# Routing, head 0, parts stores, expert gathers and the end of attention put in another order

## The edit

- The one-hot tables are laid out by half of the experts, so that each product reads 128 contiguous columns on both sides: 64 products of 128 by 128 in place of 256 of 32 by 32. The product's diagonal blocks are picked with a mask. The second one-hot factor is multiplied on DVE and no longer on POOL.
- Head 0's three parts are made by ACT and POOL and no longer by DVE alone. Its products come earlier on PE, and token numbers come ahead of its rotation on DVE.
- Every chunk of x plus xn has its own place in `expP`, so none waits for a store. POOL's queue stores `table`; the loads of expert 0 and the part stores 10 and 11 stand ahead of head 0's stores.
- Expert 0's rows are normalised and turned among the last thirds. The gather of expert e+2 is issued in round e (before: e+1, in round e, behind the scatter of e-1). The second product is taken up in halves, and the work before attention has two bank pairs.
- The loops over the middle rows of attention are written out on all engines.
- In the last group of attention the score tiles use five banks (before three), and the output tail works in quarters of a row, with the part of features 0 to 127 summed ahead.

```diff
     if last and g == NG - 1:
-        extra |= {25: ("turn", 0), 29: ("out", 0)}
+        extra |= {10: ("turn early",), 20: ("norm", 0), 23: ("turn", 0), 26: ("out half", 0), 27: ("out half", 1), 29: ("out early",)}
+        del extra[22]
...
-        base = flat[:, 2 * TPC * D:4 * TPC * D].rearrange("p (c t d) -> p c t d", c=2, t=TPC)
+        base = flat[:, :].rearrange("p (c t d) -> p c t d", c=NCH, t=TPC)
...
+            if last and g == NG - 1:
+                return (6, 7, *(SCORES[(g * TILES + n) % 3] for n in range(3)))[tile % 5]
...
-        tail_uses = [("norm", 1), ("turn", 1), ("out", 1)]
+        tail_uses = [(kind, a) for kind in ("norm late", "turn late", "out late") for a in range(2)]
+        TAIL_BANKS = (6, 7, 0, 1, 4, 5)
...
-            for c in range(NCH):
-                sp.wait_ge(s[f"x_in{c}"], 16)
-                sp.dma_start(tab_c[c, :, :, :], xs[:, c, :, :]).then_inc(s["tab_out"], 16)
-
             def store_base(c):
                 sp.wait_ge(s["base_done"], c + 1)
-                sp.dma_start(acc_c[c, :, :, :], base[:, c % 2, :, :]).then_inc(s[f"acc_out{c % 2}"], 16)
+                sp.dma_start(acc_c[c, :, :, :], base[:, c, :, :]).then_inc(s[f"acc_out{c % 2}"], 16)
...
-            for c in range(4):
+            for c in range(NCH):
                 store_base(c)
-            sp.wait_ge(s["wtok_done"], 4)
-            with nc.allow_non_contiguous_dma(reason="eight scores and two statistics of a token"):
-                sp.dma_start(table[:, D:ROW].rearrange("(t p) e -> p t e", p=P), wtok[:, :, :]).then_inc(s["wcol_out"], 16)
-            for c in range(4, NCH):
-                store_base(c)
-            for k in range(11):
+            for k in range(10):
+                store_parts(k)
+            sp.wait_ge(s["tok_ready"], 1)
+            load_expert(0, 0)
+            for k in range(10, 12):
                 store_parts(k)
             store_h0(0)
-            sp.wait_ge(s["tok_ready"], 1)
-            for c in range(2):
-                sp.wait_ge(s[f"acc_out{c}"], 16 * (NCH // 2))
-            load_expert(0, 0)
-            load_biases(0, 0)
             sp.wait_ge(s["tab_out"], 16 * NCH)
             for c in range(2):
                 sp.wait_ge(s[f"qk_out{c}"], 64)
             sp.wait_ge(s["h0_out"], 128)
             load_qk(0, 0)
-            for k in range(11, THIRDS):
+            for k in range(12, THIRDS):
...
+            tab_c = table[:, 0:D].rearrange("(c t p) d -> c p t d", p=P, t=TPC)
+            for c in range(NCH):
+                pool.wait_ge(s[f"x_in{c}"], 16)
+                nc.gpsimd.dma_start(tab_c[c, :, :, :], xs[:, c, :, :]).then_inc(s["tab_out"], 16)
...
-                nc.gpsimd.tensor_tensor(out=oh_hi[:, 1, :, :, es], in0=oh[:, :, :, es],
-                                        in1=ramp[:, 0:NT].unsqueeze(1).unsqueeze(3).broadcast_to([P, HI, NT, E // 2]),
-                                        op=ALU.mult).then_inc(s["hi_done_oh"], 1)
...
+            def head_rest(n):
+                pool.wait_ge(s["h0_hi"], n + 1)
+                nc.gpsimd.tensor_tensor(out=rot[:, 1, :], in0=rot[:, 0, :], in1=parts_h0[:, 0, :], op=ALU.subtract).then_inc(s["h0_rest"], 1)
+
+            def head_low(n):
+                pool.wait_ge(s["h0_mid"], n + 1)
+                nc.gpsimd.tensor_tensor(out=parts_h0[:, 2, :], in0=rot[:, 1, :], in1=parts_h0[:, 1, :], op=ALU.subtract).then_inc(s["h0_parts"], 1)
...
+            third_parts(11)
+            head_rest(0)
+            third_parts(12)
+            head_low(0)
+            third_parts(13)
+            head_rest(1)
+            third_parts(14)
+            head_low(1)
+            third_parts(15)
             gather(1)
...
-                if 1 <= e < E - 1:
-                    gather(e + 1)
+                if e + 2 < E:
+                    gather(e + 2)
...
                 act.wait_ge(s["scaled"], 1)
-                if c >= 2:
-                    act.wait_ge(s[f"acc_out{c % 2}"], c // 2 * 16)
+                act.wait_ge(s["turned"], NCH)
+                if c == 4:
+                    act.wait_ge(s["tl_ready"], 2)
+                if c == 5:
+                    act.wait_ge(s["st_ready"], 1)
+                    act.wait_ge(s["wtok_done"], 4)
                 for t in range(TPC):
-                    last = nc.scalar.activation(base[:, c % 2, t, :], xs[:, c, t, :], ACT.Identity, bias=shift_b[:, c, t:t + 1],
+                    last = nc.scalar.activation(base[:, c, t, :], xs[:, c, t, :], ACT.Identity, bias=shift_b[:, c, t:t + 1],
                                                 scale=scale_b[:, c, t:t + 1])
                 last.then_inc(s["base_done"], 1)
...
+            def head_high(n):
+                act.wait_ge(s["h0_done"], n + 1)
+                if n > 0:
+                    act.wait_ge(s["h0_out"], 128)
+                nc.scalar.activation(parts_h0[:, 0, :], rot[:, 0, :], ACT.Copy).then_inc(s["h0_hi"], 1)
+
+            def head_middle(n):
+                act.wait_ge(s["h0_rest"], n + 1)
+                nc.scalar.activation(parts_h0[:, 1, :], rot[:, 1, :], ACT.Copy).then_inc(s["h0_mid"], 1)
+
             for k in range(10, THIRDS):
                 high_parts(k)
                 middle_parts(k - 1)
+                if k == 12:
+                    head_high(0)
+                if k == 13:
+                    head_middle(0)
+                if k == 14:
+                    head_high(1)
+            head_middle(1)
...
-            with act.Fori(1, B - 1) as b:
+            for b in range(1, B - 1):
...
+            hif_h, lof_h = (v.rearrange("p t (h e) -> p h t e", h=2) for v in (hif, lof))
             for l in range(HI):
-                last = nc.vector.tensor_scalar(oh[:, l, :, :], hif, float(l), None, ALU.is_equal)
+                last = nc.vector.tensor_scalar(oh[:, :, :, l, :], hif_h, float(l * LO), None, ALU.is_equal)
             last.then_inc(s["oh_done"], 1)
             remainders(8)
-            dve.wait_ge(s["bo_ready"], 1)
-            dve.wait_ge(s["w_in"], 48)
-            nc.vector.tensor_tensor(out=b_o[:, :], in0=PS[:, 3, D:2 * D], in1=b_o[:, :], op=ALU.add).then_inc(s["bo_done"], 1)
+            for c in range(2):
+                dve.wait_ge(s[f"acc_out{c}"], 16 * (NCH // 2))
             for l in range(LO):
-                last = nc.vector.tensor_scalar(oh_lo[:, l, :, :], lof, float(l), None, ALU.is_equal)
+                last = nc.vector.tensor_scalar(oh_lo[:, :, :, l, :], lof_h, float(l), None, ALU.is_equal)
             last.then_inc(s["oh_done"], 1)
             remainders(9)
+            dve.wait_ge(s["oh_done"], 1)
+            for half in range(2):
+                nc.vector.tensor_tensor(out=oh_hi[:, half, :, 1, :, :].rearrange("p t l e -> p t (l e)"), in0=oh[:, half, :, :, :].rearrange("p t l e -> p t (l e)"),
+                                        in1=ramp[:, 0:NT].unsqueeze(2).broadcast_to([P, NT, HI * E // 2]), op=ALU.mult).then_inc(s["hi_done_oh"], 1)
+            remainders(10)
+            remainders(11)
+            dve.wait_ge(s["tok_ready"], 1)
+            chain(nc.vector.tensor_tensor(out=tok, in0=PS[:, 2, 0:E * 2 * HI].rearrange("p (h w e) -> p h w e", h=2, e=E // 2),
+                                          in1=own_expert.unsqueeze(1).unsqueeze(1).broadcast_to([P, 2, 2 * HI, E // 2]), op=ALU.mult))
+            nc.vector.scalar_tensor_tensor(out=token, in0=tok[:, :, HI:2 * HI, :], scalar=float(P), in1=tok[:, :, 0:HI, :],
+                                           op0=ALU.mult, op1=ALU.add).then_inc(s["tok_done"], 1)
+            dve.wait_ge(s["idx_ready"], 1)
+            nc.vector.tensor_copy(idx[:, :, :].rearrange("p (h e) l -> p h l e", h=2), PS[:, 2, 0:E * 4].rearrange("p (h l e) -> p h l e", h=2, l=4)).then_inc(s["idx_done"], 1)
+
...
-            remainders(10)
-            dve.wait_ge(s["tok_ready"], 1)
-            chain(nc.vector.tensor_copy(tok[0:LO, :, :, :].rearrange("p e w l -> p (e w l)"), PS[0:LO, 2, 0:E * 2 * HI]))
-            nc.vector.scalar_tensor_tensor(out=token[0:LO, :, :], in0=tok[0:LO, :, 1, :], scalar=float(P), in1=tok[0:LO, :, 0, :],
-                                           op0=ALU.mult, op1=ALU.add).then_inc(s["tok_done"], 1)
-            remainders(11)
-            dve.wait_ge(s["idx_ready"], 1)
-            nc.vector.tensor_copy(idx[:, :, :], PS[:, 2, 0:E * 4].rearrange("p (e l) -> p e l", e=E)).then_inc(s["idx_done"], 1)
+            remainders(12)
+            norm_rows(0, 0, 0)
+            remainders(13)
             rotate_head(1)
-            for k in range(12, THIRDS):
-                remainders(k)
+            remainders(14)
+            yT_out(0)
+            remainders(15)
...
-            fold_value_bias()
             half_third(19)
-            third(10)
             pe.wait_ge(s["bo_done"], 1)
             first_heads(0)
+            third(10)
+            third(11)
             pe.wait_ge(s["hi_part_done"], 1)
             pe.wait_ge(s["oh_done"], 2)
-            for e in range(E):
```

(101 more changed lines are left out.)

194 lines of the change are left out of this document (110 added, 84 removed).

## The computation

```python
xn = layernorm(x)
# attention, 16 heads of 16
ct_q, ct_kv = xn @ Wd_q + b, xn @ Wd_kv + b
query = heads(ct_q @ Wu_q + b) + heads(rope(ct_q @ Wq_r + b))
key = heads(ct_kv @ Wu_k + b) + heads(rope(xn @ Wk_r + b))
value = heads(ct_kv @ Wu_v + b)
attn = softmax(query @ key.T / sqrt(16 + 128 + 128)) @ value @ Wo + b
# experts, 8 of capacity 4096 / 8 = 512
scores = (tanh(xn @ gate.T) + 1) / 2
kept_w, idx = top_k(scores.T, 512)
y = layernorm(xn[idx]) * gamma + beta
o = (gelu(y @ fc1.T + b1) @ fc2.T + b2) * kept_w
out = x + attn + xn.at[idx].add(o)
```

## The kernel as it stood

| stretch, us | what runs | PE busy | DVE | ACT | POOL | granted clock |
|---|---|---|---|---|---|---|
| 50 to 82 | bisection with value tiles, base stores | 29.48 | 19.24 | 23.61 | 0.00 | 1.00 |
| 82 to 104 | bisection with thirds | 20.71 | 19.54 | 9.80 | 10.41 | 1.00 |
| 104 to 134 | positions, one-hots, head 0 | 23.91 | 27.98 | 13.81 | 16.54 | 0.89 |
| 134 to 149 | one-hot products | 15.00 | 9.46 | 1.06 | 2.14 | 0.56 |
| 149 to 200 | last thirds, head 0, stores, loads | 28.99 | 20.76 | 12.11 | 20.80 | 0.77 |
| 200 to 445 | experts | 237.56 | 85.56 | 46.45 | 83.99 | 0.99 |
| 445 to 640 | end of experts, attention row 0 | 189.08 | 156.88 | 128.60 | 12.64 | 0.98 |
| 640 to 830 | attention, looped rows | 185.71 | 154.66 | 129.57 | 7.10 | 1.00 |
| 1020 to 1204 | attention, last row without its last group | 179.52 | 148.54 | 124.79 | 6.42 | 1.00 |

### One profiled run, no edit

The page is one execution under the profiler, slowest core; times in us unless marked ns, Lnnn a source line. Parts: engine busy times, 40 slices in busy tenths (PEclk is TensorE's granted clock), DMA queues, the critical chain, the costliest instruction groups (busy, mean ns, idle before and its releaser), DMA issues.

```text
span 1269.3 us, 17560 instructions
## 1 busy us (share of the span) xinstructions
PE 1178.1 (93%) x6098; PEld 503.7 (40%) x6098; DVE 825.0 (65%) x1165; ACT 681.4 (54%) x1252; POOL 183.6 (14%) x132
## 2 busy tenths in 40 slices
PE   4998957999999999999999999989999999999987
PEld 4753623666666642222234323223332233422213
DVE  6479534333333368888887888877788888788701
ACT  3665122111111236767765677766577776577784
POOL 2215241344443210001000001000001000001000
PEclk9998787999999989999999999999999999999999
DMA  9264185377733110340330413311124113011000
GB/s 319 76 135 140 48 237 153 105 154 154 154 105 104 17 18 8 44 84 2 50 51 1 85 22 64 52 23 31 29 57 84 28 25 51 1 35 34 2 1 34
DMA packets 76139, 89.44 MB, mean 70 GB/s; under 512 B 13840, under 2 KB 60432, under 8 KB 75920
## 3 DMA queue, kind: packets, MB, share of 16 engines
q1 hardware_dynamic: 69904, 79.71, 28.1%
q0 software_dynamic: 6144, 8.56, 3.5%
HBM read 58.32 MB, written 29.52 MB: 69 GB/s over the span
## 4 chain that ended last, share of the span: by engine, by line
PE 76%; DVE 9%; issue 4%; POOL 4%; DMA 3%; ACT 3%; SPq 2%; DVEq 0%; ACTq 0%; POOLq 0%
PE PS L1349 19%; PE PS L1259 17%; PE PS L1382 16%; PE PS L1324 7%; PE PS L1308 3%; DVE marks L946 3%; POOL acc L583 2%; PE PS L1274 2%; PE PS L1159 2%; PE PS L1141 2%; PE PS L1265 1%; ACT expP L745 1%; DVE arena L989 1%; PE PS L1236 1%; DMA arena<-table,idx 1%
## 5 line engine op out<-in xcount | busy, mean ns | idle before, releaser
L946 DVE TENSOR_REDUCE marks<-PS 128x1 f32<-128x1024 f32 x512 | 605.1, 1219 | 188.3 <-PE PS L1259 108.4
L745 ACT ACTIVATE expP<-PS 128x512 f32<-128x512 f32 x1024 | 532.2, 602 | 263.4 <-PE PS L1382 260.4
L1349 PE MATMUL PS<-expP,Vg 128*17 128x512 f32 x2048 | 269.7, 599 | 0.1
L1382 PE MATMUL PS<-arena 99*128 99x512 bf16 x512 | 155.3, 380 | 6.8 <-ACT expP L745 6.2
L1259 PE MATMUL PS<-arena 96*128 96x512 bf16 x512 | 153.7, 381 | 5.9 <-DVE marks L946 5.9
L1382 PE MATMUL PS<-qkbuf 99*128 99x512 bf16 x512 | 157.6, 385 | 0.9 <-ACT expP L745 0.6
L1259 PE MATMUL PS<-qkbuf 96*128 96x512 bf16 x448 | 136.9, 387 | 12.1 <-DVE marks L946 4.6
L718 ACT ACTIVATE arena<-PS,arena 128x512 f32<-128x512 f32 x64 | 43.9, 687 | 188.0 <-PE PS L1308 188.0
L1308 PE MATMUL PS<-arena,expP 128*128 128x512 f32 x256 | 122.3, 600 | 1.6 <-DVE arena L996 1.6
L1324 PE MATMUL PS<-expP,arena 128*128 128x256 f32 x512 | 114.2, 379 | 0.0
L533 POOL COPY Vg<-V 128x544 f32 (+1 forms) x16 | 10.7, 710 | 644.4 <-PE PS L1349 644.4
(11 more groups left out here) (161 smaller groups left out, 823.5 us busy)
## 6 DMA issues: line engine op xcount, KB each, us to landing
expP<-fc SPq DMA_DIRECT2D x16, 1024.0 KB
qkbuf<-qk SPq DMA_DIRECT2D x96, 128.0 KB, 6.1
arena<-qk SPq DMA_DIRECT2D x96, 128.0 KB, 5.3
qk<-arena SPq DMA_DIRECT2D x16, 384.0 KB, 3.6
qk<-arena SPq DMA_DIRECT2D x16, 336.0 KB, 3.0
qkbuf<-x SPq DMA_DIRECT2D x8, 512.0 KB, 8.7
table<-qkbuf SPq DMA_DIRECT2D x8, 512.0 KB, 10.6
acc<-expP SPq DMA_DIRECT2D x8, 512.0 KB, 3.1
```

The costliest lines, as they stand in the source:

```text
L745: nc.scalar.activation(expP[:, p % RING * PAIRS_KT + i // G4, i % G4, :], PS[:, score_bank(g, tile), :], ACT.Exp, scale=SCALE).then_inc(s[ ...
L946: return nc.vector.tensor_reduce(nmax[:, which, n], PS[:, bank:bank + 2, :].rearrange("p b k -> p (b k)"), AX.X, ALU.max, negate=True)
L1349: ins = mm(PS[LO * j:LO * j + VW, PVB, :], Vg[:, g % 2, kt, j, :], expP[:, p % RING * PAIRS_KT + i // G4, j, :], start=kt == 0, stop=kt == ...
L1382: mm(PS[:, score_bank(g, tile), :], qkb[g][0:AUG, 1, j, kt * P:(kt + 1) * P], qkb[g][0:AUG, 0, j, half * 512:(half + 1) * 512], start=True ...
```

## Expected

TensorE was taken to bound the kernel in attention, with gains only where it waits: front 23, experts 7, entry 4, last group 6 and tail 5 sum to 45 us, from 1273.65 to 1229 us, range 1216 to 1246.

## Measured

The kernel now needs 4.1% less time.

The changed kernel takes 1219.2 us (median of 4 runs, 1218.29 to 1225.17), the one before 1272.5 us beside it: a ratio of 0.9587, 95% interval 0.9548 to 0.9627. The profiled execution has a span of 1217.9 us against 1269.3, at a granted clock of 0.994 against 0.974.

The account below looks back on a forecast made before the run.

Parts of the forecast that it names:

- The front's term: End of the front, before the experts: expert 0 expected some 23 us earlier, not the full 29.
- the late store's 9.37 us: Front: the chain waits 9.37 us for a part store issued behind head 0's stores and the first query/key load.
- the rows' 4.63: Front: the chain waits 4.63 us for expert 0's rows, normalised only after all thirds; they now hide among the thirds.
- head 0's longer way: Front: head 0's parts now cross three engines before the first query/key load can be issued; no separate size given.
- full 29: Front: the 29 us that expert 0 would come earlier in full, of which only some 23 were expected.
- the first query/key load becomes the last wait: End of the front: this load, issued after head 0's parts cross three engines, becomes the last wait; no size given.
- Hand-over between experts: Between experts' second products: about four hand-overs gain the difference between 30.18 and 31.99 us, 7 us in all.
- the difference is the late gather: Experts: second products start 30.18 us apart for 0 and 1, 31.99 for 1 and 2, because of the late gather.
- Entry into attention: Where attention begins, behind the experts: it waits less, 4 us.
- Last group: Last attention group: ACT busy 41.02 of 53 us, PE 46.41, so five banks let them overlap better: 6 us.
- Tail: Output tail of 12.3 us, PE busy only 5.44: in pieces, with half the product done ahead, it loses 5 us.
- The way to a slower kernel: Written-out middle rows starve for instructions (38 us), strided one-hot writes on DVE eat the front's gain: 1290 us; over 0.5% slower 0.02.

## Afterwards

### Why the prediction was right, and where its sizes were off

The forecast was 1229 us with a range of 1216 to 1246, and 1219.2 us was measured: inside the range, 10 us below the forecast. The sum was 23 + 7 + 4 + 6 + 5 us; the two traces have 37.4 + 2.5 + 4.3 + 2.9 + 5.0, less 0.7 in the middle of attention. The range held in part because misses on either side cancel: the front gave 14.4 us more than forecast, the hand-over and the last group 7.6 us less.

**Main cause.** The kernel is faster because the first expert gets going 37.4 of 51.4 us earlier, at 185.22 us for the same point of its second product that the kernel before reaches at 222.61. It is the joint work of several things on one path, and four of them were taken out of the changed kernel by themselves. With the 256 strided one-hot products back, the kernel took 1231.25 us (12 more than 1219.2). With expert 0's load again behind head 0's stores, and part store 11 behind these and the first query/key load, it took 1232.76 us (13.5 more). With head 0's rotation again ahead of the token numbers on VectorE and two gathers ahead of part 11 on GpSimd, 1226.2 us (7 more). With TensorE again waiting at its start for the gate's weights, 1225.93 us (4 to 7 more). The first two are clear of noise. For the other two the intervals overlap with the changed kernel's, and the traces carry them: the same point comes 5.9 and 5.0 us later. The four shifts of that point by trace, 11.8, 11.0, 5.9 and 5.0 us, come near the 37.4 us, but such a sum is no account of it: parts taken out one by one need not add up, and other parts were not taken out at all.

**They are no four gains to be had one by one.** Put into the kernel before, the first two together give nothing: 1274.76 against 1273.94 us. The time saved by the products went into VectorE's and GpSimd's queues, head 0's stores were issued 6 us later than before, and VectorE idled 20.98 us for them. With the new order of these two queues added, the kernel took 1261.46 us against 1271.37: 10 to 11 us. By the traces, shortening one chain there uncovers the next, while in the changed kernel one chain runs through all of them. What closes the rest of the way (third 11 ahead of the products, third 13 ahead of head 0's second products, the rows among the thirds, the second factor on VectorE, the base slots, `table` on GpSimd's queue) was not run as a whole in the kernel before and is read from the traces only.

**The front's term (23 us, measured 37.4) was the one mis-sized.**
- The forecast had TensorE's first wait wrong by leaving it out. It ended at 13.7 us with the gate's load and ends at 10.2 us now, and the bisection begins 3.5 us earlier. Taking the wait back costs 4 to 5 us by trace. Part of that can be luck: in a run with head 0's parts on VectorE, where nothing ahead of the bisection was changed, it began at 49.70 us, at a lower granted clock from 20 to 35 us (0.66 against 0.89).
- Of the 1.8 us gained over the bisection, the forecast had nothing. The base slots are the likely cause, by the trace alone: the step in which ScalarE waited for a 7.44 us store of x plus xn is gone from the chain.
- Of the 3.8 us gained before the products begin, the forecast had nothing. Before, GpSimd multiplied the second one-hot factor while VectorE wrote the tables, and three of VectorE's 32 writes were held 2.2 to 3.9 us each; the 32 took 12.3 us and take 4.4 now. VectorE's own multiplication, 2.9 us for the half that the first products need, takes back a part of this. No run undid this part.
- Behind the products 18.8 us were gained, where the forecast had about 13 (the late store's 9.37 us and the rows' 4.63, less head 0's longer way). Its "full 29" for the front also counts the new products as free; with its own 5 us for them, the full sum is 24.
- The products were priced right: about 5 us forecast, 3.9 us measured with a wait of 1.46 us between the halves. Their effect on what follows was not priced: the granted clock was 0.56 in the products and 0.77 in the 51 us behind them, against 1.00 and 0.90 now. The Trainium skill, "TensorE: Matmul & The Clock Gate", section "What's actually happening", has the array at 1.2 GHz unless activity releases the throttle. The trace agrees for what comes behind: the half third behind 256 small products takes 3.71 us at a granted clock of 0.50, and 1.94 us at 1.00 behind 64 full ones. In the trace TensorE was not idle when the clock fell: it was busy with small products all the while.
- That the first query/key load becomes the last wait was right (TensorE waits 6.2 us for it). That the split of head 0 over three engines costs is borne out by the trace: with its parts on VectorE alone the same point of expert 0 comes 3.9 us earlier, counted from the start of the bisection. The kernel took 1218.06 us, which is not clear of noise.

**Hand-over between experts: 7 us forecast, 2.5 measured.** The step "the difference is the late gather" failed. The gather did leave the chain (its 2.82 us stood in it before), but the rows of the next expert stand behind the current expert's last maximum on VectorE: a maximum of 1.23 us, then 3.2 us of rows, then the transposes. The period went from 31.99 to 31.47 us and not to 30.18. This term is the one where the mechanism, and not only the size, was wrong.

**Entry into attention: 4 forecast, 4.3 measured. Last group: 6 forecast, 2.9 measured.** Five banks let TensorE and ScalarE overlap, but TensorE's own work there is 48.63 us of a stretch of 51.00, 2.2 us more than before, since a part of the tail's product moved into it; the forecast took the idle time before (53.00 less 46.41) nearly whole as gain. **Tail: 5 forecast, 5.0 measured.** The chain from the last copy to the end went from 12.9 to 7.9 us. No run took out any of the parts behind the front: these sizes, 14.7 us in all, and their causes are read from the two traces.

**The way to a slower kernel did not come.** Between the first value product and the last group the two profiles differ by 0.7 us over 739 us, and that is less than the kernel before differs from itself: with loops the stretch took 738.8, 741.0 and 742.5 us in three traces (the kernel before and its two variants), and written out 739.3 to 739.5 in seven. So the written-out rows cost nothing that the looped ones do not, and they varied less. VectorE's 16 one-hot writes went from 2.3 to 3.6 us, but not by their layout: they took 2.26 us with the new layout in the kernel before, and 3.56 us with the old one in the changed kernel. In the changed kernel one of them is held 1.53 us, until a GpSimd subtraction ends.

### What to carry to other kernels

When several queues meet at one point, price a change by the whole set of chains that end there: take the part out of the finished kernel to learn what it is worth, and do not expect the same when it is put into the old one alone. A store or load that someone waits for goes ahead of the long loads in its queue; here a part store issued 19 us later, together with a load, cost 11 to 13 us. A wait that is lifted is worth only the distance to the next one on the same engine, so look for what stands behind it before counting it in full. Before reading a late mark as the work of an edit, look whether the run was late already ahead of the edit: here a start 3.6 us late hid that one variant was 3.9 us faster behind it.

### What the runs showed of the hardware

- 256 products of 32 by 32 took 14.85 us and 64 of 128 by 128 took 3.9: 58 and 61 ns each, at granted clocks of 0.56 and 1.00. Like for like they are equal: in the kernel before, the 64 products took 3.73 us when put in place of the 256, 58 ns each for both, and in the changed kernel the 256 took 15.61 us when put back, 61 ns for both. In this last run the small ones also kept their pace when the clock fell from 1.00 to 0.50 under them, 37 in two microseconds at either. So here a product and its weight load cost the same with 32 and with 128 columns. The Trainium skill, "TensorE: Matmul & The Clock Gate", section "Wait — 56ns, not 53.3ns?", puts 128 columns at 55.6 ns from start to start at 2.4 GHz, and for small ones names a floor of about 25 ns or, with hardware decode off, of about 62 ns that the sequencer spends. The 128-column products are near the first figure; the 32-column ones fit the last, and no run here shows which mode was on.
- VectorE's one-hot writes beside GpSimd were not slowed but held. Of the 32 of the kernel before, 12.3 us in all, three took 2.5, 3.9 and 2.2 us, each until one of GpSimd's three instructions ended, and the other 29 about 0.21 us. These are the three (duration in ns, least, median and most):

```profile
L928 DVE TENSOR_SCALAR expP<-qkbuf x3: 2182/2505/3859, 121.5 to 127.7; 128x256 bf16<-128x256 bf16 x3
```

  In the changed kernel, where VectorE multiplies itself (2 x 3.5 us), none of the 32 was held, and they took 4.4 us. With the contiguous layout, but the product still on GpSimd, they took 11.9 us, so it is not the layout. In the other direction a GpSimd subtraction of 2.13 us took 5.16 us beside VectorE's writes. The Trainium skill, "SBUF — State Buffer", section "Who interferes with whom", says that the two engines lock a shared pair of ports and that the loser is held for the whole instruction. The trace agrees: both directions occur, and the held writes end with the GpSimd instruction.
